# Order of one round of a two-layer cross-attention kernel on TensorE: phi-g product, t1 and attention products moved

## The diff under test

In every round from sample 1 on, `mt` is computed ahead of the transposes of the probabilities instead of behind them, and ScalarE saves it ahead of the high parts of the transposed probabilities. (The first full round, `is_second`, had this already.) In `finish`, used by all 15 rounds that have both layers, `t1` comes ahead of the attention products, six products of half 0 stand between it and `wy`, the other six between `wy` and the k and q projections, and all twelve of half 1 behind those (it was four, `t1`, five, `wy`, three and one, k and q, eleven). VectorE's list is unchanged.

```diff
--- before.py
+++ after.py
@@ -397,8 +397,8 @@
                     save_v_high(a, 2)
                     save_v_high(a, 3)
                     save_theta_high(a)
+                    save_mt(a)
                     save_pt_high(b, False)
-                    save_mt(a)
                     save_t1_high(a)
                     save_q(a)
                     if not is_last_but_one(b):
@@ -775,20 +775,18 @@
 
             def finish(a, b):
 
-                attend(b, 0, range(0, 4))
                 product_t1(a)
-                attend(b, 0, range(4, 9))
+                attend(b, 0, range(0, 6))
                 product_wy(a, 0)
                 product_wy(a, 1)
-                attend(b, 0, range(9, 3 * NT))
-                attend(b, 1, range(0, 1))
+                attend(b, 0, range(6, 3 * NT))
                 if not is_last_but_one(b):
                     project_k(a.plus(1))
                 project_q(a)
                 if is_last_but_one(b):
-                    attend(b, 1, range(1, 3))
+                    attend(b, 1, range(0, 3))
                 else:
-                    attend(b, 1, range(1, 3 * NT))
+                    attend(b, 1, range(0, 3 * NT))
 
             def slot(b, layer0, layer1):
                 a = b.plus(1)
@@ -819,8 +817,8 @@
                     for j in range(NT):
                         project_pgv(a, j)
                     project_theta(a)
+                    product_mt(a)
                     transpose_probs(b, False)
-                    product_mt(a)
                     finish(a, b)
                 else:
                     scores(b)
```

## What the kernel has to compute

```
g, phi   = g_w @ ctx + g_b, phi_w @ ctx + phi_b          (128 x 512 each)
theta    = theta_w @ x + theta_b                          (128 x 512)
y        = ((theta.T @ phi / 512) @ g.T).T
x1       = batchnorm(w_w @ y + w_b) + x                   (256 x 512)
q        = (Wq @ x1).T + bq          k = Wk @ ctx + bk    (32 wide)
v        = Wv @ ctx + bv
out      = v @ softmax(q @ k, over keys).T + x1           (256 x 512)
```

## Where the time went without the edit

| | before |
|---|---|
| time, median of 3 (lowest to highest) | 336.47 us (336.33 to 337.03) |
| profiled execution: time / span | 336.01 us / 334.2 us |
| granted TensorE clock, mean | 0.995 |
| TensorE matmul busy | 321.9 us, 96% |
| TensorE weight loads busy | 246.5 us, 74% |
| VectorE busy | 228.2 us, 68% |
| ScalarE busy | 168.6 us, 50% |
| GpSimd busy | 75.9 us, 23% |
| chain that ended last, by engine | TensorE 90%, VectorE 3%, ScalarE 3%, DMA 2% |

### Profiler output for the unedited kernel

The page is one execution under the profiler, slowest core; times in us unless marked ns, Lnnn a source line. Parts: engine busy times, 40 slices in busy tenths (PEclk is TensorE's granted clock), DMA queues, the critical chain, the costliest instruction groups (busy, mean ns, idle before and its releaser), DMA issues.

```text
span 334.2 us, 5871 instructions
## 1 busy us (share of the span) xinstructions
PE 321.9 (96%) x2038; PEld 246.5 (74%) x2039; DVE 228.2 (68%) x466; ACT 168.6 (50%) x421; POOL 75.9 (23%) x36
## 2 busy tenths in 40 slices
PE   6699799999999999999999999999999999999996
PEld 2475668778786877878687787868778786877764
DVE  3366668588666858866685886668588666858673
ACT  4624638263653826365382636538263653826450
POOL 1502050502205050220505022050502205050000
PEclk9979999999999999999999999999999999999999
DMA  7401333050602305050230506023050502301011
GB/s 256 145 0 31 122 90 123 33 180 0 206 8 88 126 31 180 0 185 26 86 126 31 180 0 192 19 86 126 31 180 0 184 28 88 124 31 56 2 63 64
DMA packets 16330, 29.51 MB, mean 88 GB/s; under 512 B 1856, under 2 KB 2112, under 8 KB 16320
## 3 DMA queue, kind: packets, MB, share of 16 engines
q1 hardware_dynamic: 16176, 29.30, 26.3%
q10 hardware_dynamic: 144, 0.07, 0.3%
HBM read 17.83 MB, written 8.39 MB: 78 GB/s over the span
## 4 chain that ended last, share of the span: by engine, by line
PE 90%; DVE 3%; ACT 3%; DMA 2%; SPq 1%; issue 1%; DVEq 0%
PE pv_ps L771 28%; PE ring_ps L643 24%; PE pv_ps L643 13%; PE s_ps L737 8%; PE s_ps L731 5%; PE ring_ps L694 4%; PE ring_ps L656 3%; PE s_ps L720 2%; PE ring_ps L703 2%; DMA ctx_sb<-ctx_dram 2%; ACT k_rep L317 1%; DVE v_l L503 1%; DVE negmax L487 1%; DVE phig L502 1%; PE ring_ps L829 1%
## 5 line engine op out<-in xcount | busy, mean ns | idle before, releaser
L271 POOL TENSOR_TENSOR ctx_l<-ctx_sb,ctx_h 128x1024 fp32r<-128x1024 f32 x15 | 36.0, 2401 | 194.5 <-DVE ctx_h L418 194.5
L327 ACT ACTIVATE probs<-s_ps,negmax 128x512 f32<-128x512 f32 x64 | 43.8, 695 | 41.9 <-DVE negmax L487 41.9
L771 PE MATMUL pv_ps<-pt_h,v_l 128*128 128x512 f32 x128 | 55.1, 430 | 0.0
L771 PE MATMUL pv_ps<-pt_h,v_h 128*128 128x512 f32 x128 | 52.0, 406 | 0.4 <-ACT pt_h L338 0.4
L527 DVE SCALAR_TENSOR_TENSOR out_sb<-pv_ps,vec,x 128x512 f32<-128x512 f32 x32 | 24.0, 751 | 39.5 <-PE pv_ps L771 39.5
L771 PE MATMUL pv_ps<-pt_l,v_h 128*128 128x512 f32 x128 | 50.8, 397 | 0.0
L487 DVE TENSOR_REDUCE negmax<-s_ps 128x1 f32<-128x512 f32 x64 | 39.8, 684 | 6.0 <-PE s_ps L731 6.0
L277 POOL TENSOR_TENSOR x_l<-x_sb,x_h 128x1024 fp32r<-128x1024 f32 x16 | 38.4, 2402 | 23.8 <-DVE x_h L424 23.8
L356 ACT ACTIVATE q_parts<-s_ps,vec 128x128 f32<-128x128 f32 x16 | 5.9, 368 | 64.6 <-PE s_ps L720 64.6
L533 DVE TENSOR_TENSOR pt_l<-s_ps,pt_h 128x512 fp32r<-128x512 f32 x62 | 38.4, 680 | 0.1
L737 PE MATMUL s_ps<-pack_a,probs 128*128 128x128 f32 x248 | 30.2, 272 | 2.0 <-ACT probs L332 2.0
(11 more groups left out here) (89 smaller groups left out, 557.6 us busy)
## 6 DMA issues: line engine op xcount, KB each, us to landing
ctx_sb<-ctx_dram SPq DMA_DIRECT2D x16, 512.0 KB, 3.8
x_sb<-x_dram SPq DMA_DIRECT2D x16, 512.0 KB, 4.5
out_dram<-out_sb SPq DMA_DIRECT2D x32, 256.0 KB, 2.1
k_rep<-k_rep SPq DMA_DIRECT2D x48, 64.0 KB, 2.0
pgv_raw<-w_pgv_dram SPq DMA_DIRECT2D x1, 512.0 KB, 5.4
pack_b<-w_pack_b_dram SPq DMA_DIRECT2D x1, 256.0 KB, 5.9
pack_a<-w_pack_a_dram SPq DMA_DIRECT2D x1, 192.0 KB, 5.5
vec<-vectors_dram ACTq DMA_DIRECT2D x1, 71.5 KB, 3.3
```

The costliest lines, as they stand in the source:

```text
L271: nc.gpsimd.tensor_tensor(ctx_l[b.parity][:], ctx_sb[b.parity][:], ctx_h[b.parity][:].bitcast(F32), ALU.subtract).then_inc(ctx_l_done, 1)
L327: nc.scalar.activation(probs[:, j, :], s_ps[j][:], ACT.Exp, bias=negmax[:, j:j + 1], accum_out=rowsum[:, j:j + 1]).then_inc(exp_done, 1)
L771: last = nc.tensor.matmul(pv_ps[c][:], v[p][:, i, c * P:(c + 1) * P], pt[:, i, :], start=(step == 0), stop=(step == 3 * NT - 1))
```

## Measured

Slower: a run takes 2.8% more time than it did.

| | before | after |
|---|---|---|
| time, median | 336.40 us (335.47 to 337.03, 4 runs) | 346.33 us (346.17 to 346.77, 4 runs) |
| ratio to before, 95% interval | | 1.0284 (1.0242 to 1.0326) |
| span of the profiled execution | 334.2 us | 344.6 us |
| granted TensorE clock, mean | 0.995 | 0.990 |
| TensorE matmul busy | 321.9 us, 96% | 331.5 us, 96% |

What follows compares the result with a forecast made beforehand. The prediction took TensorE to bound steady rounds, at 19.50 us each. Its terms summed as 7 + 4.5 - 1.5 = 10 us, from 336.5 to about 346.5 us, range 342 to 349.5.

Steps and rivals of the forecast that it cites:

- TensorE sets the time, so every new wait on it is paid in full: In a steady round TensorE's chain runs without a gap, 19.50 us a round; the change can only return small gaps or open waits.
- The phi-g product loses 0.5 us in each of 14 rounds, 7 us: Behind theta, the product waits for VectorE's last projection save, ending at 172.47 us; it starts near 172.7 instead of about 172.17.
- The low half of t1 comes late and costs 0.3 us in 15 rounds, 4.5 us: At wy0's third product, weights are in at T+4.35 (T: first transpose), while TensorE would be there at T+4.06.
- Fewer changes between kinds of products give back 0.1 us a round, 1.5 us: The step from first to second attention product, behind the phi-g product, is 0.32 us where 0.24 is usual; perhaps 0.1 returns.
- x1 is in time for k and q with six products behind wy: Six instead of four products lie between wy1 and the k and q projections, so VectorE's x1 reaches them in time.
- On the other side, both waits could shrink to nothing, as VectorE idles 1.01 us before its saves: VectorE and its partners run ahead, both waits vanish and only 0.1 us a round stays: about 335 us; faster given 0.04.

## Review

### Why the forecast of 346.5 us held, and which of its terms did not

**The main cause.** The phi-g product (`mt`) reads what VectorE saves of all four projections of the round, and waited for the low parts of v too, as the last of them closes the save. Ahead of the change 1.75 us of transposes stood between theta and this product and covered the last save. With the product directly behind theta, TensorE is free at about 157.18 us and can load the weights only at 157.53, when VectorE's last save (156.73 to 157.47 for phi-g and the low part of v) is through. That start is 0.35 us late, and the first weight load no longer runs under other matmuls; together it costs 0.47 us a round (the difference between rounds with and without the wait), 6.6 us in 14 rounds. Moving this product alone made the kernel 6.6 us slower (343.45 against 336.88 us). Leaving the product where the change put it, but saving phi-g ahead of the low parts of v, brought the round from 20.16 to 19.69 us and the kernel to 338.51 us, 1.5 us above the kernel before of the same series (337.04) instead of 9.9. That is more than the 6.6 us of the rounds: in the profiled executions another 1.5 us lies in the opening (first steady round at 46.84 instead of 48.30 us), where the clock differed, as told below; what is left stays open.

**The second cause.** The third product of `wy0` needs the low half of `t1`, which VectorE makes only after the four low parts of the transposed probabilities (2.49 us). The change left six attention products to cover it, no longer the phi-g product and nine. The wait is 0.19 us a round, 2.8 us in 15 rounds. (In the profiled execution it shows in 14 of them: in the first, at a lower clock, the six attention products took 2.13 us and covered it.) With nine attention products ahead of `wy` it was gone, and the round went from 20.16 to 19.98 us. In times, set against the kernel before of the same series each, this took 2.7 us off the loss (from 9.9 to 7.2), and 2.0 us where phi-g was saved first (338.51 to 336.54).

Point by point:

- *TensorE sets the time, so every new wait on it is paid in full.* Right for steady rounds. The parts add up: 19.50 + 0.47 + 0.19 = 20.16 us, what the round of the changed kernel takes.
- *The phi-g product loses 0.5 us in each of 14 rounds, 7 us.* Right: 0.47 us and 6.6 us.
- *The low half of t1 comes late and costs 0.3 us in 15 rounds, 4.5 us.* The mechanism was right, the size was off: 0.19 us and 2.8 us. The forecast set the weights at T+4.35 us, T being the first transpose, by adding a whole weight load of 0.19 us behind the save and a wake-up. In the trace T is 158.53, the save ends at 162.60 (T+4.07) and the product's record starts at 162.66 (T+4.13), together with its load. The next starts stand 0.31 and 0.34 us apart, 0.18 us more than usual in all.
- *Fewer changes between kinds of products give back 0.1 us a round, 1.5 us.* Wrong. With both waits taken away (phi-g saved first, nine attention products ahead of `wy`) the changed order takes 19.51 us a round, against 19.50 before; nothing was given back. The 0.32 us between the first two attention products behind the phi-g product, read as a gap, was no loss that a new order saves: with that order the nine attention products ahead of `wy` take 2.10 us in one piece behind `t1`, and took 0.94 + 1.17 = 2.11 us before, in two pieces behind the phi-g product and `t1`.
- *x1 is in time for k and q with six products behind wy.* Right: k and q take 0.57 and 0.44 us, as before. Nine ahead of `wy` leave only three behind it, and in the last round with both layers, which has no k product, q then waited for x1: that round took 17.18 us instead of 16.96, once in the kernel.
- *On the other side, both waits could shrink to nothing, as VectorE idles 1.01 us before its saves.* It didn't. That idle time is a wait for ScalarE's high part of v and stayed at 1.01 us; VectorE had nothing it could do earlier in its own order.

So 346.5 us against 346.33 was partly luck: the two waits were put 0.4 and 1.7 us too high, 1.5 us was taken off for gaps that gave nothing back, and a part of the loss was not in the sum at all. The waits account for 6.6 + 2.8 = 9.4 us of the 9.9. In the profiled executions, whose spans differ by 10.4 us, the 13 steady rounds and the one behind them make 9.3, and the opening is 1.2 us longer: the first steady round begins at 48.30 us instead of 47.11. There the forecast lacked a term, the granted clock of TensorE from 30 to 40 us. The rows of the windows of the kernel before and of the kernel after (window: length, busy time and instructions of TensorE, weight loads, VectorE, ScalarE, GpSimd, clock, DMA share, GB/s):

```profile
30.00:40.00 10.00, 8.04 (x52) 6.35 (x45) 7.75 (x17) 7.53 (x19) 0.00 (x0) 1.00 0.40 125
```

```profile
30.00:40.00 10.00, 8.04 (x44) 6.69 (x41) 7.92 (x18) 7.75 (x18) 0.00 (x0) 0.87 0.36 125
```

The chain of the kernel after shows what that stretch cost: sixteen transposes 2.39 us, `t1` 0.85 and six attention products 2.13. In the kernel before the transposes at this place took 1.94, `t1` 0.43, and six attention products take 1.40 in a steady round. That is 1.6 us more, of which 0.4 are offset, as this stretch began at 36.13 us instead of 36.56. The kernel before:

```profile
36.56 1.94 PE s_ps L737 x16
...
39.42 0.43 PE ring_ps L703 x2
```

The kernel after:

```profile
36.13 2.39 PE s_ps L737 x16
38.52 0.85 PE ring_ps L703 x2
39.38 2.13 PE pv_ps L771 x6
```

The new order alone does not bring this about: the kernel with phi-g saved first, whose order on TensorE is that of the change, had a clock of 1.00 in the same window and 1.94 us for the transposes. The kernel with both waits taken away had 0.83 there, and that execution took 337.04 us. Whether the change makes the lower level more frequent is not shown. It blurs comparisons of times by a microsecond or more, which is why the rounds carry the attribution.

The Trainium skill, "Perfetto Trace Analysis", section "Optimization Strategy", advises finding the gaps of the engine that should be full, then the semaphore that ends them, then making that dependency start sooner or finish faster; for a bubble that repeats it names too little room for the next tile as what may lie behind. The first part is what took the loss back here, by VectorE's order of saves. The repeated bubble of this case was no lack of room: it went without any new buffer.

### What to carry to other kernels

A product that is moved ahead on a full engine needs its inputs earlier: find the last save it reads, and compare the end of that save with the moment the engine is free at the new place, not at the old one. Work between a producer and its consumer is cover; count it in microseconds and take away what the change moves. If the last save carries two results under one semaphore, saving the needed one first can hide the wait (here 0.47 us a round) without moving a product.

### What the runs showed of the hardware

- A wait can hide in the busy time of TensorE. In the changed kernel the matmul rows give 0.19 us of idle time before the phi-g product, the weight load rows 0.63 us; rounds with and without this wait differ by 0.47 us. The difference between rounds is the measure.
- A weight load that had to wait is followed by its matmul at once in the records (157.53 and 157.53 us, 162.65 and 162.66 us), where one that did not wait starts 0.23 us ahead of it (153.15 and 153.38 us). At `wy` the wait shows in the distances between starts, 0.31 and 0.34 us for 0.235.
- TensorE's granted clock differs from run to run of the same kernel. The kernel before took 335.74 us at a mean clock of 0.995 and 339.89 at 0.985. In the profiles the clock is below full speed only in the opening, where TensorE waits for the other engines in between (from 30 to 40 us 0.83 to 1.00 in six kernels), and 1.00 from 50 us on. Where it was at the lower of its two levels (1.2 and 2.4 GHz), `t1` took 0.85 us instead of 0.43, twice the time.
